# A GNN cell on one core: set-up reordered over the queues, and the last stores on two queues

## Chip, cores and metric

One core of a Trainium2 chip. The metric is device time in microseconds (us) of one execution of the kernel.

## The reference

One step of a gated graph cell over 512 graphs of 50 nodes, with 128 features, in float32:

```python
hidden = emb[items]                                   # (512, 50, 128), emb (12501, 128)
input_in  = A[:, :, :n] @ (hidden @ w_in.T + b_in) + b_iah
input_out = A[:, :, n:] @ (hidden @ w_out.T + b_out) + b_oah
gi = concat(input_in, input_out) @ w_ih.T + b_ih      # split in i_r, i_i, i_n
gh = hidden @ w_hh.T + b_hh                           # split in h_r, h_i, h_n
resetgate = sigmoid(i_r + h_r)
inputgate = sigmoid(i_i + h_i)
newgate = tanh(i_n + resetgate * h_n)
out = newgate + inputgate * (hidden - newgate)
```

The indices lie in a larger range than the table and are clamped to it; negative ones count from its end.

## The kernel before

**Work.** The 512 graphs are taken in 64 chunks of 8 (400 nodes each), two chunks making one of 32 pairs k. GpSimd gathers the rows of emb of a chunk into h_nat with four indirect DMAs (line 280), in a ring of four buffers; the row numbers are in idx_all, 64 partitions for each of two row groups s. SyncE loads a pair of A with eight DMAs (load_A, lines 212 to 219) into A_sq, two buffers, in squares of 32 x 32 with 25 used; the unused columns have to be zero, apart from slots for row sums and a column of ones. VectorE sums the rows of A (sum_rows, line 425), puts the sums in the slots (put_hi, put_lo) and turns all squares at once (turn_A, line 451) into AT. TensorE turns the gathered rows (line 597, ps_h), multiplies them with A (aggregate, line 611, ps_u), and forms the gates: products of the combined weights C with h and u, each in a high and a low float32r part (gate, line 621), and rows for the biases (add_rows, line 628). ScalarE makes the high parts, the sigmoids and the tanh, VectorE the low parts and the elementwise steps. VectorE turns the result of a pair (line 459) into oT, and SyncE stores it with four DMAs (store, lines 237 to 242), each of 32 partitions.

**Order.** Each engine has its own program, written out by hand, and its instructions run in order; semaphores join them. The loop `chunks` (line 192) calls each engine's step for the first four chunks, a hardware loop over the middle, and the last four. DMAs of SyncE and of ScalarE stand in the program of the engine and are issued in that order.

**Set-up.** SyncE: items (line 210), two biases (225, 226), a wait for A_zeroed (227), load_A(0), two biases, load_A(1), a bias, then after rows_zeroed the two rows of bg_rows (234, 235); all seven biases count on biases_in. ScalarE: the four weight loads (288 to 291), a first Sigmoid (294) with its table load, then copies of the turned weights (w_ihT, 297 and 298), and the high parts of C. VectorE: clears warm, items_f (372), both A_sq (375), ones_rows, b_rows and bg_rows (377 to 379), puts the ones (381 to 386), builds `used` (392), then works the items out: add V where negative (399, 401), clamp (406). The items lie as 32 pairs in partitions and 800 items each (line 60). TensorE turns them in 8 transposes (line 569) and VectorE casts them into idx_all (409); idx_made releases GpSimd's gathers and then lo_rows and hi_rows are built (414 to 420). Then VectorE runs sum_rows(0), put_hi, put_lo and turn_A(0) (461 to 465), waits for rows_zeroed and biases_in (468, 469), builds b_rows (473, 474), C_lo (478, 481), sum_rows(1), and the splits of h and u of chunk 0, and last v_lo, v_mask and v_rows (507 to 511), which set setup_done. TensorE: items (569), nine transposes of weights (576 to 578), the C products ps_r and ps_z (633, 634), row_sum_rows (585, 587; it needs b_rows and bg_rows), transpose_h(0) (597), aggregate(0) (611), and then the steps; the first gate of chunk 0 that needs v_rows is ps_r in line 621, behind setup_done (line 655). GpSimd: ident (260, 262), the four buffers h_nat cleared (266), then the gathers.

## Time and profile before

| | us |
|---|---|
| median of 3 runs (lowest, highest) | 488.51 (487.69, 489.38) |
| the profiled execution | 486.68 |
| its span | 484.9 |
| busy: TensorE, VectorE, GpSimd, ScalarE | 459.7, 385.6, 260.9, 215.5 |

The span is from the first to the last event that the profile holds, and the execution's own time has 1.8 us more around it. Times in rows are from the span's start. A busy TensorE is one with matmuls in flight. The chain of waits follows the work that ended last back to what released it. A row of the timeline gives start, duration (of all merged instructions together), engine, line, operation, tiles and their shapes, and in brackets how long the engine sat idle before it and what released it; SPq and ACTq are DMA issues of SyncE and ScalarE.

### The profile page before, as it was taken

The page shows a single profiled execution, that of the slowest core. Times are in us where ns is not written, and L with a number is a line of the kernel's source. Part 1 is how long each engine was busy: PE and PEld are TensorE (multiplying, and loading weights), DVE is VectorE, ACT ScalarE, POOL GpSimd, SP SyncE. Part 2 cuts the span into 40 slices and gives each one's busy share as a digit, 9 for nine tenths or more (in the row PEclk, how much of TensorE's full clock was granted, in tenths as well). Part 3 has the DMA queues.
Part 4 walks back from the last instruction along what each step waited for, and adds up shares of the span by engine and source line. Part 5 has one row for each costly group of instructions (what it writes and reads, how often), then busy time and mean ns, then how long its engine had stood idle before and what let it go on. Part 6 is the DMA issues. An engine that isn't in the chain of part 4 may idle for free.

```text
span 484.9 us, 11012 instructions
## 1 busy us (share of the span) xinstructions
PE 459.7 (95%) x3419; PEld 427.0 (88%) x3419; DVE 385.6 (80%) x639; ACT 215.5 (44%) x424; POOL 260.9 (54%) x266
## 2 busy tenths in 40 slices
PE   3389999999999999999999999999999999999993
PEld 2169999999999999999999999999999999999992
DVE  5447888888888898888888988888888888888873
ACT  2125444544454445444544544454445444544441
POOL 3776555655655565556555655565556556555000
PEclk9999999999999999999999999999999999999998
DMA  4533555554555555455555554455555544554222
GB/s 98 76 56 58 87 84 87 84 83 72 77 86 86 86 81 84 74 79 82 87 82 87 84 81 78 72 86 85 84 84 83 83 74 76 87 86 68 34 35 34
DMA packets 218193, 37.49 MB, mean 77 GB/s; under 512 B 213538, under 2 KB 215076, under 8 KB 218180
## 3 DMA queue, kind: packets, MB, share of 16 engines
q1 hardware_dynamic: 208900, 23.47, 35.3%
q0 software_dynamic: 8192, 13.15, 12.8%
q10 hardware_dynamic: 1088, 0.72, 0.5%
q8 instruction: 5, 0.08, 0.1%
q14 instruction: 8, 0.07, 0.0%
HBM read 27.85 MB, written 13.11 MB: 84 GB/s over the span
## 4 chain that ended last, share of the span: by engine, by line
PE 93%; SPq 3%; DVE 2%; DMA 0%; issue 0%; ACT 0%; DVEq 0%
PE ps_z L621 22%; PE ps_r L621 22%; PE ps_in L621 17%; PE ps_u L611 11%; PE ps_hn L621 7%; PE ps_h L597 6%; PE ps_r L628 5%; SPq L217 3%; PE ps_z L628 2%; PE ps_in L628 1%; PE ps_in L585 1%; SPq L223 0%; DMA bg_rows<-in_L_rec_b_hh_dram 0%; DVE A_sq L375 0%; PE ps_in L587 0%
## 5 line engine op out<-in xcount | busy, mean ns | idle before, releaser
L280 POOL DMA_INDIRECT h_nat<-in_L_rec_emb_dram,idx_all x256 | 258.4, 1009 | 184.3 <-PE ps_u L611 113.5
L351 ACT ACTIVATE r_sb<-ps_r 128x400 f32<-128x400 f32 x64 | 32.3, 505 | 163.7 <-PE ps_r L628 163.7
L531 DVE SCALAR_TENSOR_TENSOR t_sb<-ps_hn,bhn_sb,r_sb 128x400 f32<-128x400 f32 x64 | 40.6, 634 | 48.0 <-ACT r_sb L351 46.1
L611 PE MATMUL ps_u<-AT,h_nat 64*128 64x100 f32 x1024 | 74.7, 272 | 0.0
L611 PEld LDWEIGHTS ps_u<-AT,h_nat 64*128 64x128 f32 x1024 | 69.6, 190 | 0.3 <-issue 0.3
L502 DVE TENSOR_TENSOR u_lo<-ps_u,u_hi 128x800 fp32r<-128x800 f32 x64 | 62.8, 981 | 1.3 <-ACT u_hi L328 1.3
L328 ACT ACTIVATE u_hi<-ps_u 128x800 fp32r<-128x800 f32 x64 | 53.5, 835 | 1.1 <-PE ps_u L611 1.1
L358 ACT ACTIVATE n_sb<-p_sb 128x400 f32<-128x400 f32 x64 | 34.5, 539 | 42.7 <-DVE p_sb L539 42.7
L547 DVE TENSOR_TENSOR e_sb<-d_sb,z_sb 128x400 f32<-128x400 f32 x64 | 37.0, 577 | 18.5 <-ACT z_sb L363 18.5
L621 PE MATMUL ps_in<-u_hi,C_hi 128*128 128x400 f32 x128 | 50.9, 397 | 0.0
L363 ACT ACTIVATE z_sb<-ps_z 128x400 f32<-128x400 f32 x64 | 32.3, 504 | 31.1 <-PE ps_z L621 31.1
L621 PE MATMUL ps_r<-u_hi,C_hi 128*128 128x400 f32 x128 | 44.2, 345 | 1.5 <-DVE v_rows L511 1.5
L628 PE MATMUL ps_r<-rs_bd,v_rows 64*128 64x200 f32 x128 | 44.4, 347 | 0.0
L628 PE MATMUL ps_z<-rs_bd,v_rows 64*128 64x200 f32 x128 | 44.3, 346 | 0.0
L621 PE MATMUL ps_z<-u_lo,C_hi 128*128 128x400 f32 x128 | 44.3, 346 | 0.0
L621 PE MATMUL ps_z<-u_hi,C_hi 128*128 128x400 f32 x128 | 44.3, 346 | 0.0
L621 PE MATMUL ps_r<-u_hi,C_lo 128*128 128x400 f32 x128 | 44.3, 346 | 0.0
L621 PE MATMUL ps_r<-u_lo,C_hi 128*128 128x400 f32 x128 | 44.1, 345 | 0.0
L621 PE MATMUL ps_in<-u_lo,C_hi 128*128 128x400 f32 x128 | 44.1, 345 | 0.0
L621 PE MATMUL ps_z<-u_hi,C_lo 128*128 128x400 f32 x128 | 44.1, 344 | 0.0
L621 PE MATMUL ps_in<-u_hi,C_lo 128*128 128x400 f32 x128 | 43.8, 342 | 0.0
L539 DVE TENSOR_TENSOR p_sb<-ps_in,t_sb 128x400 f32<-128x400 f32 x64 | 36.8, 575 | 4.1 <-PE ps_in L621 0.2
(100 smaller groups left out, 1048.8 us busy)
## 6 DMA issues: line engine op xcount, KB each, us to landing
out_dram<-oT SPq DMA_DIRECT2D x128, 100.0 KB
A_sq<-in_r_A_dram SPq DMA_DIRECT2D x256, 39.1 KB
h_nat<-in_L_rec_emb_dram,idx_all POOLq DMA_INDIRECT x256, 3.1
w_ih_sb<-in_L_rec_w_ih_dram ACTq DMA_DIRECT2D x1, 384.0 KB, 3.5
w_hh_sb<-in_L_rec_w_hh_dram ACTq DMA_DIRECT2D x1, 192.0 KB, 3.4
items_sb<-in_r_items_dram SPq DMA_DIRECT2D x1, 100.0 KB, 2.6
w_in_sb<-in_L_rec_w_in_dram ACTq DMA_DIRECT2D x1, 64.0 KB, 3.4
w_out_sb<-in_L_rec_w_out_dram ACTq DMA_DIRECT2D x1, 64.0 KB, 3.3
```

The lines of the kernel that those rows point to most:

```text
L280: pool.indirect_dma_start(out=h_nat[j][:, t, :], out_offset=None, in_=emb, in_offset=bass.IndirectOffsetOnAxis(ap=idx_all[:, at:at + 1], a ...
L328: act.activation(dst, src, ACT.Copy).then_inc(u_hi_made, 1)
L351: act.activation(r_sb[par][:, :], ps_r[:, 0:CT], ACT.Sigmoid).then_inc(r_made, 1)
L358: act.activation(n_sb[par][:, :], p_sb[par][:, :], ACT.Tanh).then_inc(n_made, 1)
L363: act.activation(z_sb[par][:, :], ps_z[:, 0:CT], ACT.Sigmoid).then_inc(z_made, 1)
L502: dve.tensor_tensor(dst, src, hi, ALU.subtract).then_inc(u_lo_made, 1)
L531: dve.scalar_tensor_tensor(out=t_sb[par][:, :], in0=ps_hn[:, 0:CT], scalar=bhn_sb[:, 0:1], in1=r_sb[par][:, :], op0=ALU.add, op1=ALU.mult) ...
L539: dve.tensor_tensor(p_sb[par][:, :], ps_in[:, 0:CT], t_sb[par][:, :], ALU.add).then_inc(p_made, 1)
L547: dve.tensor_tensor(e_sb[par][:, :], d_sb[par][:, :], z_sb[par][:, :], ALU.mult).then_inc(e_made, 1)
L611: last = pe.matmul(u[:, g], h_nat[j][rows, g, :], A_of, start=True, stop=True)
L621: last = pe.matmul(psum[:, 0:CT], w, x, start=first and n == 0, stop=ends and n == len(products) - 1, skip_group_check=True)
L628: return pe.matmul(psum[:, s * CT // 2:s * CT // 2 + CT // 2], v_rows[rows, g * H:g * H + H], rs_bd[j // 2][rows, j % 2 * CT // 2:j % 2 * ...
```

## The change

SyncE issues the items, and then both loads of A, each behind a zero fill of its own buffer; the fill of A_sq[1] is done by GpSimd. The seven biases are issued by ScalarE behind the weights. The items are loaded with four graphs in each of 128 partitions, are worked out there, and four transposes of 128 columns bring the numbers for both row groups, which VectorE casts in two instructions. Of items_f only the unused columns are filled. The clears of b_rows and ones_rows stand behind that cast, b_rows is built ahead of sum_rows(0), and ScalarE makes v_hi ahead of place_rows(0). The last pair's four stores are issued two by SyncE and two by ScalarE.

```diff
--- before.py
+++ after.py
@@ -57,7 +57,7 @@
 
 
     out_pairs = out.rearrange("(k b) i f -> k (b i) f", b=2 * CB).rearrange("k (tb t) (hq h) -> k hq t tb h", t=SQ, h=SQ)
-    items_rows = items.rearrange("(k b) i -> k (b i)", b=2 * CB)
+    items_rows = items.rearrange("(p g) i -> p (g i)", g=CTILES)
 
     ctx = ExitStack()
     with ctx:
@@ -96,9 +96,10 @@
         v_mask = sb("v_mask", [128, G * H])
         v_rows = sb("v_rows", [128, G * H], fp32r)
         warm = sb("warm", [128, 1])
-        items_sb = sb("items_sb", [NP, 2 * CT], i32)
-        items_f = sb("items_f", [NP, PTILES, 4, SQ])
-        items_neg = sb("items_neg", [NP, 2 * CT])
+
+        items_sb = sb("items_sb", [128, CTILES * N], i32)
+        items_f = sb("items_f", [128, CTILES, 2, 2 * SQ])
+        items_neg = sb("items_neg", [128, CTILES * N])
         idx_all = sb("idx_all", [128, B // 2], u32)
 
 
@@ -134,7 +135,8 @@
 
         warm_zeroed = sem("warm_zeroed")
         items_zeroed = sem("items_zeroed")
-        A_zeroed = sem("A_zeroed")
+        A_zeroed = [sem(f"A_zeroed{i}") for i in range(2)]
+        ones_put = sem("ones_put")
         rows_zeroed = sem("rows_zeroed")
         ones_step = sem("ones_step")
         h_zeroed = sem("h_zeroed")
@@ -153,6 +155,7 @@
         rows_done = sem("rows_done")
         v_hi_made = sem("v_hi_made")
         C_hi_made = sem("C_hi_made")
+        b_rows_step = sem("b_rows_step")
         b_rows_made = sem("b_rows_made")
         v_step = sem("v_step")
         setup_done = sem("setup_done")
@@ -202,6 +205,11 @@
         def number(c):
             return isinstance(c, int)
 
+        def store_square(eng, k, hq):
+
+            rows = out_pairs[bass.ds(k, 1), hq, :, :, :].rearrange("k t tb h -> (k t) tb h")
+            eng.dma_start(rows, oT[hq * SQ:hq * SQ + SQ, :, :]).then_inc(out_stored, 16)
+
         block = ctx.enter_context(nc.Block())
 
 
@@ -218,28 +226,15 @@
                                          A_squares[bass.ds(k, 1), s, q, :, :, d, :].rearrange("k i n j -> (k i) n j"))\
                               .then_inc(A_loaded[at_pair], 16)
 
-            def load_column(at, b):
-                with nc.allow_non_contiguous_dma(reason="a bias, once, a feature on each partition"):
-                    sp.dma_start(at, b.rearrange("(g p) -> p g", p=128)).then_inc(biases_in, 16)
-
-            load_column(b_sb[:, 0:1], b_in)
-            load_column(b_sb[:, 1:2], b_out)
-            sp.wait_ge(A_zeroed, 1)
-            load_A(0, 0)
-            load_column(b_sb[:, 2:3], b_iah)
-            load_column(b_sb[:, 3:4], b_oah)
-            load_A(1, 1)
-            load_column(bhn_sb[:, 0:1], b_hh[2 * H:3 * H])
-            sp.wait_ge(rows_zeroed, 1)
-            sp.dma_start(bg_rows[0:1, :], b_ih.rearrange("(o k) -> o k", o=1)).then_inc(biases_in, 16)
-            sp.dma_start(bg_rows[1:2, 0:2 * H], b_hh[0:2 * H].rearrange("(o k) -> o k", o=1)).then_inc(biases_in, 16)
+            for k in range(2):
+                sp.wait_ge(A_zeroed[k], 1)
+                load_A(k, k)
 
             def store(k):
 
                 sp.wait_ge(outT_done, k + 1)
                 for hq in range(4):
-                    rows = out_pairs[bass.ds(k, 1), hq, :, :, :].rearrange("k t tb h -> (k t) tb h")
-                    sp.dma_start(rows, oT[hq * SQ:hq * SQ + SQ, :, :]).then_inc(out_stored, 16)
+                    store_square(sp, k, hq)
 
             def step(c, m, j):
                 k, par = 2 * m + j // 2, j % 2
@@ -251,7 +246,9 @@
                     store(k - 1)
 
             chunks(sp, step)
-            store(NCH // 2 - 1)
+            sp.wait_ge(outT_done, NP)
+            for hq in range(2):
+                store_square(sp, NP - 1, hq)
             sp.wait_ge(out_stored, 64 * (NCH // 2))
 
 
@@ -262,11 +259,12 @@
             pool.affine_select(out=ident[:, :], in_=ident[:, :], compare_op=ALU.not_equal, fill=1.0,
                                base=0, pattern=[[-1, 128]], channel_multiplier=1).then_inc(ident_made, 1)
 
+            pool.memset(A_sq[1][:], 0.0).then_inc(A_zeroed[1], 1)
             for t in h_nat:
                 last = pool.memset(t[:], 0.0)
             last.then_inc(h_zeroed, 1)
 
-            pool.wait_ge(idx_made, 1)
+            pool.wait_ge(idx_made, 2)
 
             pool.wait_ge(h_zeroed, 1)
 
@@ -289,6 +287,17 @@
             act.dma_start(w_in_sb[:, :], w_in).then_inc(weights_in, 16)
             act.dma_start(w_out_sb[:, :], w_out).then_inc(weights_in, 16)
             act.dma_start(w_hh_sb[:, :, :], w_hh.rearrange("(g p) k -> p g k", p=128)).then_inc(weights_in, 16)
+
+            def load_column(at, b):
+                with nc.allow_non_contiguous_dma(reason="a bias, once, a feature on each partition"):
+                    act.dma_start(at, b.rearrange("(g p) -> p g", p=128)).then_inc(biases_in, 16)
+
+            for n, b in enumerate((b_in, b_out, b_iah, b_oah)):
+                load_column(b_sb[:, n:n + 1], b)
+            act.wait_ge(rows_zeroed, 1)
+            act.dma_start(bg_rows[0:1, :], b_ih.rearrange("(o k) -> o k", o=1)).then_inc(biases_in, 16)
+            act.dma_start(bg_rows[1:2, 0:2 * H], b_hh[0:2 * H].rearrange("(o k) -> o k", o=1)).then_inc(biases_in, 16)
+            load_column(bhn_sb[:, 0:1], b_hh[2 * H:3 * H])
 
             act.wait_ge(warm_zeroed, 1)
             act.activation(warm[:, :], warm[:, :], ACT.Sigmoid)
@@ -327,16 +336,15 @@
                 dst = u_hi[par][:, :, :].rearrange("p d (s t) -> p s d t", s=2)
                 act.activation(dst, src, ACT.Copy).then_inc(u_hi_made, 1)
 
-            place_rows(0, 0)
 
             act.wait_ge(C_done, 1)
             act.activation(C_hi[:, 0, :], ps_r[:, 0:G * H], ACT.Copy)
             act.activation(C_hi[:, 1, :], ps_z[:, 0:G * H], ACT.Copy).then_inc(C_hi_made, 1)
+            act.wait_ge(rows_done, 1)
+            act.activation(v_hi[:, :], ps_in[:, 0:G * H], ACT.Copy).then_inc(v_hi_made, 1)
+            place_rows(0, 0)
             copy_h(0, 0)
             split_u(0, 0)
-
-            act.wait_ge(rows_done, 1)
-            act.activation(v_hi[:, :], ps_in[:, 0:G * H], ACT.Copy).then_inc(v_hi_made, 1)
 
             def step(c, m, j):
                 k, par = 2 * m + j // 2, j % 2
@@ -364,35 +372,24 @@
 
 
             chunks(act, step)
+            act.wait_ge(outT_done, NP)
+            for hq in range(2, 4):
+                store_square(act, NP - 1, hq)
 
 
         @block.vector
         def _(dve):
             dve.memset(warm[:, :], 0.0).then_inc(warm_zeroed, 1)
-            dve.memset(items_f[:], SKIP).then_inc(items_zeroed, 1)
-
-            for par in range(2):
-                last = dve.memset(A_sq[par][:], 0.0)
-            last.then_inc(A_zeroed, 1)
-            dve.memset(ones_rows[:], 0.0).then_inc(ones_step, 1)
-            dve.memset(b_rows[:], 0.0)
+            dve.memset(A_sq[0][:], 0.0).then_inc(A_zeroed[0], 1)
             dve.memset(bg_rows[:], 0.0).then_inc(rows_zeroed, 1)
-
-            dve.wait_ge(A_zeroed, 1)
-            for par in range(2):
-                last = dve.memset(A_sq[par][:, :, 0, ONES:ONES + 1], 1.0)
-            last.then_inc(A_zeroed, 1)
-            dve.wait_ge(ones_step, 1)
-            dve.memset(ones_rows[:, :].rearrange("p (Q j) -> p Q j", j=SQ)[:, :, ONES:ONES + 1], 1.0).then_inc(ones_step, 1)
-
-
+            body = items_f[:].rearrange("p g e (q j) -> p (g e q) j", q=2)
+            dve.memset(body[:, :, PART:SQ], SKIP).then_inc(items_zeroed, 1)
 
             dve.wait_ge(ident_made, 2)
             squares = ident[:, :].rearrange("p (Q j) -> p Q j", j=SQ)
             dve.tensor_copy(used[:, 0:P2].rearrange("p (Q j) -> p Q j", j=PART), squares[:, :, 0:PART])
             dve.tensor_copy(used[:, P2:128].rearrange("p (Q j) -> p Q j", j=SQ - PART), squares[:, :, PART:SQ])\
                .then_inc(used_made, 1)
-            dve.wait_ge(items_zeroed, 1)
             dve.wait_ge(items_in, 16)
             neg = items_neg[:, :]
             given = items_sb[:, :]
@@ -400,14 +397,25 @@
             dve.wait_ge(items_step, 1)
             dve.tensor_tensor(neg, given, neg, ALU.add).then_inc(items_step, 1)
             dve.wait_ge(items_step, 2)
+            dve.wait_ge(items_zeroed, 1)
+            for e in range(2):
+                once = items_f[:, :, e, :].rearrange("p g (q j) -> p g q j", q=2)[:, :, :, 0:PART]
+                dve.tensor_scalar(once, neg.rearrange("p (g q j) -> p g q j", g=CTILES, q=2), 0.0, float(V - 1),
+                                  ALU.max, ALU.min).then_inc(items_step, 1)
+            for n in range(2):
+                dve.wait_ge(A_zeroed[n], 1)
+                dve.memset(A_sq[n][:, :, 0, ONES:ONES + 1], 1.0).then_inc(ones_put, 1)
+
+            dve.wait_ge(items_transposed, 1)
             for s in range(2):
-                body = items_f[:, :, 2 * s:2 * s + 2, 0:PART]
-                of_s = neg.rearrange("p (s n q j) -> p s n q j", s=2, n=PTILES, q=2)[:, s]
-                dve.tensor_scalar(body, of_s, 0.0, float(V - 1), ALU.max, ALU.min).then_inc(items_step, 1)
-
-            dve.wait_ge(items_transposed, 1)
-            dve.tensor_copy(idx_all[:, :].rearrange("p (k n) -> p k n", n=PTILES),
-                            ps_h[:, 0:B // 2].rearrange("p (n k) -> p k n", n=PTILES)).then_inc(idx_made, 1)
+                half = slice(s * HALF, s * HALF + HALF)
+                dve.tensor_copy(idx_all[half, :].rearrange("p (k x g) -> p k x g", x=2, g=CTILES),
+                                ps_h[half, 0:B].rearrange("p (g k s x) -> p s k x g", g=CTILES, s=2, x=2)[:, s])\
+                   .then_inc(idx_made, 1)
+            dve.memset(b_rows[:], 0.0).then_inc(b_rows_step, 1)
+            dve.memset(ones_rows[:], 0.0).then_inc(ones_step, 1)
+            dve.wait_ge(ones_step, 1)
+            dve.memset(ones_rows[:, :].rearrange("p (Q j) -> p Q j", j=SQ)[:, :, ONES:ONES + 1], 1.0).then_inc(ones_step, 1)
 
 
             low = squares[:, :, PART + 2:PART + 4]
@@ -458,14 +466,7 @@
                     dve.wait_ge(out_stored, 64 * k)
                 dve.transpose(oT[:, :, :].rearrange("p tb h -> p (tb h)"), o_sb[:, :]).then_inc(outT_done, 1)
 
-            dve.wait_ge(A_zeroed, 2)
-            sum_rows(0, 0, 0)
-            put_hi(0, 0)
-            put_lo(0, 0)
-            turn_A(0, 0)
-
-
-            dve.wait_ge(rows_zeroed, 1)
+            dve.wait_ge(b_rows_step, 1)
             dve.wait_ge(biases_in, 112)
             for d in range(2):
                 rows = b_rows[:, d, :].rearrange("p (Q j) -> p Q j", j=SQ)
@@ -473,6 +474,12 @@
                 dve.tensor_copy(sums, b_sb[:, d:d + 1].unsqueeze(2).to_broadcast([128, 4, RS]))
                 last = dve.tensor_copy(rows[:, :, ONES:ONES + 1], b_sb[:, 2 + d:3 + d].unsqueeze(2).to_broadcast([128, 4, 1]))
             last.then_inc(b_rows_made, 1)
+
+            dve.wait_ge(ones_put, 2)
+            sum_rows(0, 0, 0)
+            put_hi(0, 0)
+            put_lo(0, 0)
+            turn_A(0, 0)
 
             dve.wait_ge(C_hi_made, 1)
             dve.tensor_tensor(C_lo[:, 2, :], ps_hn[:, 0:G * H], C_hi[:, 2, :].bitcast(fp32), ALU.subtract)
@@ -565,9 +572,9 @@
 
             pe.wait_ge(items_step, 4)
             pe.wait_ge(used_made, 1)
-            for n in range(PTILES):
-                last = pe.transpose(ps_h[:, n * NP:n * NP + NP],
-                                    items_f[:, n, :, :].rearrange("p Q j -> p (Q j)"), ident[0:NP, 0:NP])
+            for g in range(CTILES):
+                last = pe.transpose(ps_h[:, g * 128:g * 128 + 128], items_f[:, g, :, :].rearrange("p e j -> p (e j)"),
+                                    ident[:, :])
             last.then_inc(items_transposed, 1)
 
             pe.wait_ge(weights_in, 64)
@@ -592,7 +599,7 @@
                 if not (number(c) and c < 1):
                     pe.wait_ge(hT_hi_made, c)
                 else:
-                    pe.wait_ge(idx_made, 1)
+                    pe.wait_ge(idx_made, 2)
                 for t in range(CTILES):
                     last = pe.transpose(ps_h[:, t * P2:t * P2 + ROWS], h_nat[j][0:ROWS, t, :], used[0:ROWS, 0:ROWS])
                 last.then_inc(hT_done, 1)
```

## Rows read from the trace of the kernel before

**Rows 1.** Windows of the loop: engines, granted clock, DMA share, GB/s.

```profile
60.00:460.00 400.00, 400.00 (x3043) 376.24 (x3041) 336.30 (x546) 189.81 (x374) 224.38 (x223) 1.00 0.51 80
```

**Rows 2.** Chain that ended last, first 45 us: start, us, what.

```profile
3.21 0.92 DVE A_sq L375
...
19.60 1.93 DMA bg_rows<-in_L_rec_b_hh_dram
...
26.58 1.00 PE ps_h L597 x4
...
30.47 0.99 DVE u_lo L502
...
33.09 1.91 PE ps_r L621 x9
...
39.34 0.42 PE ps_h L597 x4
```

**Rows 3.** Timeline, SyncE's queue: start, us, queue, line, tile, count.

```profile
1.20 0.41 SPq L223 DMA_DIRECT2D b_sb<-in_L_rec_b_in_dram  x1
...
4.14 5.98 SPq L217 DMA_DIRECT2D A_sq<-in_r_A_dram  x8
10.16 0.82 SPq L223 DMA_DIRECT2D b_sb<-in_L_rec_b_iah_dram  x1
...
11.50 7.00 SPq L217 DMA_DIRECT2D A_sq<-in_r_A_dram  x8
```

**Rows 4.** Issues of the first 45 us: KB, us to landing.

```profile
h_nat<-in_L_rec_emb_dram,idx_all POOLq DMA_INDIRECT x25, 3.3
...
w_hh_sb<-in_L_rec_w_hh_dram ACTq DMA_DIRECT2D x1, 192.0 KB, 3.4
items_sb<-in_r_items_dram SPq DMA_DIRECT2D x1, 100.0 KB, 2.6
```

**Rows 5.** Timeline, from the items to the first gather.

```profile
1.43 1.91 POOL L266 MEMSET h_nat<- 128x512 f32 x4
...
5.72 0.98 DVE L401 TENSOR_TENSOR items_neg<-items_sb,items_neg 32x800 f32<-32x800 int32 x1
...
7.47 1.03 PE L569 MATMUL ps_h<-ident,items_f 32*128 32x32 f32 x8 [7.47 <-DVE items_f L406]
...
8.54 0.42 DVE L409 CAST idx_all<-ps_h 128x256 uint32<-128x256 f32 x1 [1.17 <-PE ps_h L569]
...
9.90 1.14 POOL L280 DMA_INDIRECT h_nat<-in_L_rec_emb_dram,idx_all  x1 [6.56 <-DVE idx_all L409]
```

**Rows 6.** Timeline: weights, ScalarE's start, first sum over A, TensorE's idle.

```profile
2.28 0.46 ACTq L291 DMA_DIRECT2D w_hh_sb<-in_L_rec_w_hh_dram  x1
2.76 1.28 ACT L294 ACT_TABLE_LOAD   x1 [2.76 <-issue]
...
8.44 0.47 PE L576 MATMUL ps_r<-ident,w_ih_sb 128*128 128x128 f32 x1
...
11.58 1.65 PE L633 MATMUL ps_r<-w_ihT,w_in_sb 128*128 128x384 f32 x2 [0.96 <-ACT w_ihT L298]
...
12.45 0.99 DVE L425 TENSOR_REDUCE rs<-A_sq 128x32 f32<-128x800 f32 x1 [2.83 <-DMA A_sq<-in_r_A_dram]
...
13.93 1.25 DVE L451 STREAM_TRANSPOSE AT<-A_sq 128x1024 f32<-128x1024 f32 x1
...
22.09 2.92 PE L585 MATMUL ps_in<-w_ihT,b_rows 128*128 128x384 f32 x4 [7.58 <-DVE b_rows L474]
```

**Rows 7.** Windows around the landing of the weights: DMA share is next to last.

```profile
3.00:4.00 1.00, 0.00 (x0) 0.00 (x0) 0.84 (x2) 1.00 (x1) 0.34 (x1) 1.00 0.98 297
...
5.00:6.00 1.00, 0.00 (x0) 0.00 (x0) 0.96 (x6) 0.00 (x0) 0.00 (x0) 1.00 0.40 69
```

**Rows 8.** Timeline, the last pair's stores.

```profile
480.13 2.18 SPq L242 DMA_DIRECT2D out_dram<-oT  x4
```

**Rows 9.** Windows of the last pair's stores: DMA share is next to last.

```profile
481.00:484.00 3.00, 0.00 (x0) 0.00 (x0) 0.00 (x0) 0.00 (x0) 0.00 (x0) 0.66 0.87 136
```


## Prediction

> **What bounds the kernel now.** I read the windows of the loop first, then the chain of waits of the first 45 us, the timeline engine by engine there, and last the end of the kernel. In the loop TensorE is never idle: 400.00 us busy of 400 between 60 and 460 us, VectorE 336, GpSimd 224, DMA at 0.51 [rows 1]. Nothing in the change touches an instruction of that stretch, so a saving lies before the loop runs at its pace, or behind it. Before it, the first product of chunk 0 that needs everything (ps_r, line 621) starts at 33.09 [rows 2]. From there the chain stays on TensorE, so a microsecond taken off 33.09 is a microsecond off the end.
>
> Backwards from 33.09 the chain is TensorE from 22.09 on [rows 6], with u_lo and the split of v on VectorE at the end [rows 2]; it started at 22.09 because b_rows waited for the last bias, which SyncE issued at 19.60 and which had landed at 21.53 [rows 2]. That issue stood behind two sets of loads of A on the same queue, 4.14 to 10.12 and 11.50 to 18.50 [rows 3], and the first set stood behind three fills of 1,024 elements on VectorE, the last 0.92 us from 3.21 [rows 2]. TensorE had begun the weight products at 11.58 and stood idle for 7.58 us ahead of 22.09, from 14.51 on, for want of b_rows [rows 6]. That idle is the price of the queue order.
>
> **The change, part by part.**
>
> *Start of A.* SyncE loses all seven bias issues, and waits for one fill and not three. A fill and the gap behind it are 0.92 + 0.16 us [rows 2], so load_A(0) starts at 4.14 - 2 x 1.08 = 1.98. Its eight issues take 5.98 and the next eight, beside the gathers, 7.00 [rows 3]: they end at 7.96 and 14.96. A's last issue ended at 10.12 and the sum over A began at 12.45 [rows 3, 6], so landing is 2.33 behind: A(0) at 10.3, A(1) at 17.3. The fill of A_sq[1] moves to GpSimd: four fills of 512 elements took 1.91 there [rows 5], so 1,024 cost about 0.96, from 1.5 to 2.5; SyncE wants it at 7.96. Cost nothing, with 5.5 us of cover. The zeroing of h_nat then ends at 4.3, ahead of idx.
>
> *Biases on ScalarE's queue.* They follow w_hh, whose issue ends at 2.74 [rows 6]. A column alone took 0.41, one right behind A's backlog 0.82 [rows 3]: seven issues are 2.9 to 5.7 us, ending at 5.6 to 8.4; I take 5.6, as the 0.41 was seen while ScalarE's own issues ran beside it. Landing 1.93 from issue start [rows 2] or up to 2.33 gives 7.3 to 10.7. Queued behind them on ScalarE: the table load, 1.28 [rows 6], done by 7.2 to 9.9 with the warming activation; the first copy of w_ihT is wanted at 8.7 (below). The wait for rows_zeroed has its fill done by about 2.4 and costs nothing.
>
> *Items.* They land at 0.76 + 2.6 = 3.4 [rows 4]. Their operations now have 200 elements in 128 partitions, not 800 in 32. The add of 800 took 0.98 [rows 5]; a quarter of its streaming plus the same fixed part is about 0.36 (an estimate), the others about 0.22 each: done at 4.5. Four transposes of 128 columns come in place of eight of 32 (1.03 in all) [rows 5]; one takes 0.47 and the next follow at 0.21 (nine of the weights end 2.2 after 8.44, and the copies of w_ihT take the 0.9 up to 11.58) [rows 6], so 1.1. Then two casts of 256 elements, 0.42 [rows 5] and overlapping, 0.78: idx at 6.4. The first gather came 0.94 after the cast [rows 5], so 7.4 and not 9.90: 2.5 earlier. The moved clears of b_rows and ones_rows stand behind idx and end, with lo_rows, near 7.9. The fourth gather starts 4.05 after the first and lands 3.3 later [rows 4]: h of chunk 0 at 14.8, and chunk 1, four issues of 1.3 later, at 20.0.
>
> *TensorE.* It is free for the weights at 5.6, but are they there? w_hh landed at 2.28 + 3.4 = 5.7 [rows 4, 6]. Between 3 and 4 us the DMA share is 0.98, and A alone takes 0.40 [rows 7]. A now starts at 1.98: 0.40 of some 3 us, less what A had there before, is 0.9 us of work put among the weights. I take 6.5, with 5.7 and 7.5 as bounds. The transposes then start 1.9 us earlier than 8.44, and all that follows them on the slow pace keeps its length: w_ihT at 9.6, C products 9.7 to 12.6 (11.58 to 14.51 before), their two successors at once, since the biases are in b_rows at 8 to 11.2. From the start of that row-sum product to the first ps_r it was 33.09 - 22.09 = 11.0 us [rows 2, 6]. 12.6 + 11.0 = 23.6. On the way TensorE wants h at 12.6 + 4.5 = 17.1 (26.58 - 22.09) [rows 2, 6], which is there since 14.8, and A(0) turned by 18.1, there by 10.3 + 1.48 + 1.25 = 13.1 [rows 6]. VectorE must take the sum over A(1) before it can split h of chunk 0: 17.3 + 1.48 = 18.8, against hT_hi at 19.1 (the transposes of h end at 18.1, and ScalarE copies twice at 0.5). So that wait, next in line, hides with 0.3 us to spare, and up to 1 us more hides before u_lo is wanted. Setup: 33.1 - 23.6 = **9.5 us**, bounds 8.5 and 10.3 by the weights' landing.
>
> *The last stores.* Four issues take 2.18 [rows 8], one after the other; two queues would halve that. But from 481 to 484 the DMA engines are at 0.87 [rows 9]: 2.6 us of work in 3.0, so at most 0.4 can go in the drain, and interleaving two queues might also cost as much. Issue time alone would say 1.09. I take 0.3, nearest to the drain, bounds -0.4 and 1.1. The Trainium skill, "DMA: Bandwidth & Descriptors", section "Issuing engines are not separate DMA queues", says that issuing from several engines saves only the sequencer's issue time; by that this term would be 1.1 us, not 0.3.
>
> Sum: 9.5 + 0.3 = 9.8 us. The profiled execution took 486.68 with a span of 484.9, so it would become 476.9. The median shown, 488.51, is 1.83 above it; a change in a serial prologue shifts both alike, so the median becomes **478.7**.
>
> **The rivals.**
>
> *A. One shared issue path.* ScalarE's and SyncE's issues may not run side by side, and the 2.9 us of biases then push A back: A(0) issued by 10.9, A(1) by 17.9, landed at 20.2, summed at 21.7. Splitting h, u_lo and v follow in order: 0.57, then 33.09 - 30.47 = 2.62 [rows 2], ps_r at 24.9 to 25.0. That is 8.1 + 0.3 = 8.4 less: 480.1. For it: the column of 0.82 behind A [rows 3]. Against: the column of 0.41 at 1.20 [rows 3] ran while ScalarE issued weights, and was no longer. The same page, section "Queues, rings and completion order", says that the two engines own a row of rings each but no descriptor generator of their own; by that the time would be 480.1.
>
> *B. The clock rises inside the setup.* Four transposes took 1.00 us at 26.58 and 0.42 at 39.34 [rows 2], so TensorE worked at its slow pace, that of 1.2 GHz, until some point before 33.09, though the windows print a granted clock of 1.00 [rows 1, 7]. It had then worked since 22.09 with hardly a break, after 7.6 us of idle [rows 6]. Without that idle the rise may come sooner. Then A(1) decides: summed at 18.8, h split at 19.4, plus 2.62: ps_r at 22.0, a saving of 11.1 + 0.3 = 11.4: 477.1. Against: the stretch from 7.5 to 14.5 did not raise it, and 9 us from 22.09 did not. The Trainium skill, "TensorE: Matmul & The Clock Gate", section "What's actually happening", has throttled as the default and sustained activity as what lifts it; by that rule the gapless work from 9.7 on would lift it early and give 477.1.
>
> *C. Slower.* The same clock, the other way: TensorE's work from 5 to 23 us is thinner and comes with short idles, and if the clock stays at the slow pace into the loop, each us there costs half a us. To eat 9.8 us and 1.5 more it must stay slow for 22.6 us behind 23.6, until 46. Its price at 50 us is 13.2 - 9.8 = 3.4 more: 491.9. Against: from 9.7 on the work is longer and denser than the stretch that raised the clock before.
>
> *D. No change.* The wait of b_rows is replaced by an equal one: the bias pieces queue behind the weights on ScalarE's rings and land only near 20. That gives about 488. Against: the last weights land at 5.7, and DMA drops to a share of 0.40 then [rows 7].
>
> **How the numbers follow.** Forecast 0.58, A 0.19, B 0.15, C 0.03, D 0.03, and 0.02 for a mixture near A. The forecast's own bounds, 8.5 - 0.4 to 10.3 + 1.1, span 477.1 to 480.4; A with its issues at 0.5 each and a late landing goes to 481.2; B with a full tail saving to 476.3. A median of three moves by some 0.8 (487.69 to 489.38). The range is 476.1 to 481.4. A measurement of this kernel tells 0.3%, about 1.5 us, from no change. Faster by more: 0.58 + 0.19 + 0.15 + 0.02 = 0.94; within: D, 0.03; slower: C, 0.03.
>
> **What would show it.** After the change the row-sum product should start near 12.6, right behind the C products with no wait for b_rows, the first gather near 7.4, the weight transposes near 6.5, the first ps_r near 23.6, and the last ps_z minus the first ps_r should be as before. Issues of A around 2 to 16 us of clearly more than 6 and 7 us a set would show A; transposes of h at 0.42 for four ahead of ps_r, B. It is wrong if the chain there ends on A_sq's second load or on h_nat, if the weights land after 7.5, or if the drain of the last stores does not end near 484 - 9.5 - 0.3.

## The result, and the profile after

The changed kernel takes 482.36 us (median of 4 runs, 481.05 to 482.96) against 488.94 for the kernel before: a ratio of 0.9865, 95% interval 0.9835 to 0.9895, so 6.6 us less. Measured again beside other kernels it was 481.31, ratio 0.9846 (0.9819 to 0.9873). It is faster, as forecast, but by two thirds to three quarters of the 9.8 us, and the first median lies outside the range.

The chain of waits after, start and duration, first 50 us; the DMA row counts from the start of its issue, and the second fence is that issue in SyncE's timeline:

```profile
2.01 0.34 SPq L225
...
3.00 2.04 SPq L225
...
5.08 1.28 SPq L225
...
9.94 1.88 SPq L225
...
17.30 3.88 DMA A_sq<-in_r_A_dram
...
21.21 1.00 DVE rs L433
...
22.64 0.57 DVE hT_lo L500
23.20 0.90 DVE u_lo L509
...
25.06 0.63 DVE v_rows L518
...
25.73 3.37 PE ps_r L628 x9
...
35.41 1.65 PE ps_r L628 x9
```

```profile
17.30 0.99 SPq L225 DMA_DIRECT2D A_sq<-in_r_A_dram  x1
```

It does not pass through the biases or the row-sum product any more. It runs down SyncE's issues of A (the first set 2.01 to 9.90, the second 9.94 to 18.29), waits until 21.2 for the second set, and then goes through VectorE in its order: the sum over A(1), the split of h, u_lo, v_rows. The first ps_r is at 25.73 (33.09 before [rows 2], 23.6 forecast), and its nine products take 3.37 us and not 1.91. The second ps_r comes 9.68 us behind it; before it was 7.23, from 33.09 to 40.32.

The timeline after, where it answers to [rows 5, 6]:

```profile
1.43 0.94 POOL L262 MEMSET A_sq<- 128x1024 f32 x1
...
2.32 1.91 POOL L264 MEMSET h_nat<- 128x512 f32 x4
...
2.43 1.88 DVE L390 COPY used<-ident 128x100 f32<-128x100 f32 x1
...
3.30 1.13 DVE L396 TENSOR_SCALAR items_neg<-items_sb 128x200 f32<-128x200 int32 x1
...
6.35 0.47 PE L583 MATMUL ps_r<-ident,w_ih_sb 128*128 128x128 f32 x1
...
6.53 0.87 DVE L412 CAST idx_all<-ps_h 64x256 uint32<-64x256 f32 x2 [1.16 <-PE ps_h L576]
...
8.34 1.14 POOL L278 DMA_INDIRECT h_nat<-in_L_rec_emb_dram,idx_all  x1 [4.10 <-DVE idx_all L412]
...
8.64 0.18 DVE L474 COPY b_rows<-b_sb 128x12 f32<-128x12 f32 x1
...
9.49 1.65 PE L640 MATMUL ps_r<-w_ihT,w_in_sb 128*128 128x384 f32 x2 [0.96 <-ACT w_ihT L307]
...
12.21 2.38 PE L592 MATMUL ps_in<-w_ihT,b_rows 128*128 128x384 f32 x4
...
14.52 0.91 PE L594 MATMUL ps_in<-bg_rows,ones_rows 2*128 2x384 f32 x2
...
15.45 0.64 PE L604 MATMUL ps_h<-used,h_nat 122*128 122x122 f32 x4
...
21.09 1.05 PE L604 MATMUL ps_h<-used,h_nat 122*128 122x122 f32 x4 [3.93 <-DMA h_nat<-in_L_rec_emb_dram,idx_all]
```

The weight transposes start at 6.35, the C products at 9.49, the row-sum product directly behind them near 12.2, with b_rows ready since 9.0. That part is as forecast. The other rows are not. VectorE's two copies into `used` last until 4.3, so the indices and the first gather (8.34) are 0.9 us late. TensorE turns h of chunk 0 at 15.45 and multiplies it with A until 17.2, then stands still for 3.9 us until the gather of chunk 1 is in.

Windows after (TensorE busy is the first figure behind the comma; granted clock, DMA share and GB/s stand last):

```profile
17.00:19.00 2.00, 0.16 (x4) 0.00 (x0) 0.44 (x1) 1.04 (x2) 1.39 (x3) 1.00 0.52 77
19.00:21.00 2.00, 0.00 (x0) 0.00 (x0) 0.00 (x0) 0.00 (x0) 1.69 (x2) 0.97 0.57 84
21.00:23.00 2.00, 1.05 (x4) 0.69 (x4) 1.72 (x4) 0.83 (x2) 1.39 (x3) 0.50 0.47 74
...
29.00:31.00 2.00, 2.00 (x20) 1.97 (x20) 0.00 (x0) 0.00 (x0) 1.63 (x2) 0.50 0.47 71
31.00:33.00 2.00, 2.00 (x17) 1.90 (x15) 0.80 (x2) 1.23 (x2) 1.46 (x2) 0.96 0.53 83
```

TensorE works 0.16 us between 17 and 21; the granted clock then falls from 1.00 to 0.50, that is to 1.2 GHz, and rises near 31.

The span fell from 484.9 to 480.2, 4.7 us. The pieces: first ps_r 7.36 earlier; chunk 0 longer by 9.68 - 7.23 = 2.45; from the second ps_r to the last ps_z 436.90 against 436.92; from there to the end 7.89 against 7.66. -7.36 + 2.45 - 0.02 + 0.23 = -4.70. (Single executions of one kernel on one chip differ by up to 4.3 us. The profiled one before, 486.68, lies 2.3 under its median, the one after, 481.95, 0.4 under its own: the medians are the measure of the gain, and this sum tells where it goes.)

### The profile page after: what moved, and what is told of

Its sections match the earlier page's. It is cut to its first block, busy times and chain, and to the rows that moved or that the text cites. A ratio compares the mean times of both kernels' runs of the same rounds, so it can differ in the third digit from the quotient of the medians.

```text
span 480.2 us, 11005 instructions
## 1 busy us (share of the span) xinstructions
PE 459.8 (96%) x3415; PEld 427.8 (89%) x3415; DVE 384.9 (80%) x639; ACT 215.6 (45%) x424; POOL 262.6 (55%) x267
## 4 chain that ended last, share of the span: by engine, by line
PE 93%; SPq 3%; DVE 2%; DMA 1%; issue 0%; ACT 0%; DVEq 0%
PE ps_r L628 22%; PE ps_z L628 22%; PE ps_in L628 17%; PE ps_u L618 10%; PE ps_hn L628 7%; PE ps_h L604 5%; PE ps_r L635 5%; SPq L225 3%; PE ps_z L635 2%; PE ps_in L635 2%; DMA A_sq<-in_r_A_dram 1%; DVE oT L467 0%; DVE rs L433 0%; DVE A_sq L383 0%; DVE u_lo L509 0%
## 5 line engine op out<-in xcount | busy, mean ns | idle before, releaser
L604 PE MATMUL ps_h<-used,h_nat 122*128 122x122 f32 x256 | 37.7, 270 | 3.9 <-DMA h_nat<-in_L_rec_emb_dram,idx_all 3.9
```

Source lines behind the costliest of these rows:

```text
L604: last = pe.transpose(ps_h[:, t * P2:t * P2 + ROWS], h_nat[j][0:ROWS, t, :], used[0:ROWS, 0:ROWS])
```

## The experiments

Theory 1: VectorE's wait for the second set of A, ahead of chunk 0's splits, sets the first ps_r. Theory 2: the gather of chunk 1 sets it. Theory 3: the clock's fall in TensorE's idle lengthens chunk 0. Times are medians; ratios are to the kernel before.

**The biases alone** (the kernel before, with all seven biases on ScalarE and b_rows ahead of sum_rows(0)).

```diff
-            load_column(b_sb[:, 0:1], b_in)
...
             load_A(0, 0)
-            load_column(b_sb[:, 2:3], b_iah)
...
+            for n, b in enumerate((b_in, b_out, b_iah, b_oah)):
+                load_column(b_sb[:, n:n + 1], b)
```

> The kernel before, with one part of the change: the seven biases on ScalarE's queue behind the weights, and b_rows built ahead of sum_rows(0). Theory (the biases' place in SyncE's queue was the whole wait; the rest of the change only moves waits that are then covered by A and the gathers): the row-sum product starts near 14.5, the first ps_r near 25.5, and the time is 481 to 483, about that of the whole change. Rival (the earlier items and fills carry a good part): the first ps_r near 27 to 28 and the time 484 to 485.

Measured: 481.89, ratio 0.9865 (0.9839 to 0.9892), the first ps_r at 26.06. The whole gain is in this one part. In this kernel A still waits for all three fills:

```profile
4.14 6.80 SPq L217 DMA_DIRECT2D A_sq<-in_r_A_dram  x8
...
21.59 0.99 DVE L424 TENSOR_REDUCE rs<-A_sq 128x32 f32<-128x800 f32 x1 [2.46 <-DMA A_sq<-in_r_A_dram]
```

The sum over A(1) begins at 21.59, against 21.21 in the changed kernel, which starts to load A 2.13 us earlier. So that earlier start, on which the forecast counted in full, brings 0.4 us.

**The biases back on SyncE** (the changed kernel with its other parts, and sum_rows(0) ahead of b_rows again).

> The changed kernel with the seven biases back on SyncE, at their places among the loads of A, and sum_rows(0) ahead of b_rows again. Theory (the biases are the gain): the last bias lands near 20, the row-sum product starts near 20.3, the first ps_r near 31, and the time is 485.5 to 487.5, so that items, fills and stores alone are worth 2 us. Rival (they are worth half of the gain): 484 or less.

Measured: 487.69, ratio 0.9990 (0.9968 to 1.0013); first ps_r at 33.74. The other parts show no gain alone, less than the 2 us expected. A starts 2 us earlier, but its first set takes 1.8 us longer to issue than the 5.98 of the kernel before [rows 3], and the last bias, behind both sets, is issued at 20.14 and not 19.60:

```profile
2.15 7.80 SPq L225 DMA_DIRECT2D A_sq<-in_r_A_dram  x8
```

**The sum over A(1) behind v_rows.**

```diff
-            sum_rows(1, 0, 1)
-            put_hi(1, 1)
-            put_lo(1, 1)
...
                                      in1=v_mask[:, :], op0=ALU.mult, op1=ALU.add).then_inc(setup_done, 1)
+            sum_rows(1, 0, 1)
+            put_hi(1, 1)
+            put_lo(1, 1)
```

> The changed kernel, with sum_rows(1), put_hi and put_lo behind v_rows on VectorE in place of ahead of the split of h. Theory 1 (the wait for the second load of A, which stands ahead of chunk 0's splits on VectorE, sets the first ps_r at 25.7): u_lo starts near 18.1, v_rows ends near 20.7, and the first ps_r starts near 23, now held by TensorE's own wait for the gather of chunk 1 (21.1); the kernel is 2 to 3 us faster than the changed kernel, about 479.7. Theory 2 (the gather of chunk 1, or the clock, sets it): the first ps_r stays within 0.5 us of 25.7 and the time near 482.4. The clock: TensorE still idles from 17.2 to 21.1, so the granted clock still falls to 0.5 near 21 in either theory.

Measured: 477.63, ratio 0.9784 (0.9756 to 0.9811). The timeline of this kernel:

```profile
18.47 0.99 DVE L506 TENSOR_TENSOR u_lo<-ps_u,u_hi 128x800 fp32r<-128x800 f32 x1 [0.16 <-ACT u_hi L337]
...
20.42 0.62 DVE L515 SCALAR_TENSOR_TENSOR v_rows<-v_hi,hi_rows,v_mask 128x384 fp32r<-128x384 f32 x1
...
20.94 0.94 PE L604 MATMUL ps_h<-used,h_nat 122*128 122x122 f32 x4 [3.38 <-DMA h_nat<-in_L_rec_emb_dram,idx_all]
...
22.68 0.54 PE L628 MATMUL ps_r<-u_hi,C_hi 128*128 128x400 f32 x1
```

u_lo and v_rows come 4.6 us earlier than in the changed kernel, and the transposes of chunk 1, held by its gather, are now what is late. Theory 1 holds for the first ps_r, theory 2 describes the next wait. The gain over the changed kernel (4.7 us to its first median, 3.7 to its second) was more than the 2 to 3 us expected: the clock still falls at 21 but is up again by 24.4, and the second ps_r comes 7.93 us behind the first, at 30.61.

**The fill of A_sq[1] back on VectorE,** behind the cast of the indices.

```diff
-            pool.memset(A_sq[1][:], 0.0).then_inc(A_zeroed[1], 1)
...
+            dve.memset(A_sq[1][:], 0.0).then_inc(A_zeroed[1], 1)
```

> The changed kernel, with the zero fill of A_sq[1] on VectorE behind the cast of the indices, so that GpSimd clears h_nat 0.9 us earlier. Theory (VectorE's copies into used, 1.88 us each in the trace after, wait for GpSimd's fills): the copies end near 3.4 and not 4.3, the first gather starts near 7.4 and not 8.34, the transposes of chunk 1 near 20.2; the first ps_r does not move, since the second load of A holds it, and the time is within 0.5 us of 482.4. Rival (the copies wait for something else): they still end near 4.3 and the first gather stays at 8.3.

Measured: 480.90, ratio 0.9849 (0.9822 to 0.9875). The timeline:

```profile
2.43 0.99 DVE L389 COPY used<-ident 128x100 f32<-128x100 f32 x1
2.50 0.94 DVE L390 COPY used<-ident 128x28 f32<-128x28 f32 x1
...
7.46 1.14 POOL L277 DMA_INDIRECT h_nat<-in_L_rec_emb_dram,idx_all  x1 [4.11 <-DVE idx_all L407]
```

The copies end at 3.4, with GpSimd's fills, and the gathers start 0.9 us earlier. That the first ps_r would not move was wrong in this run (24.88): A's second set was summed at 20.32. Over the profiled runs in which the second set is loaded beside the gathers and summed as it lands, that time varies from 19.9 to 22.1, so 0.9 us there is not shown to be the edit's. The time is 1.5 us under the first median of the changed kernel, outside the 0.5 expected, and within 0.5 of the second, 481.31: no gain is shown.

**The clock held** by five products that nothing reads.

```diff
             pe.wait_ge(C_split, 1)
+            for _ in range(5):
+                pe.matmul(ps_z[:, 0:G * H], w_out_sb[:, :], w_ihT[:, 1, :], start=True, stop=True)
```

> The changed kernel, with five more float32 products of 128 columns by 384 into ps_z behind the wait for C_split, whose result nothing reads (a later product starts ps_z anew): they fill TensorE's idle from 17.4 to about 21. Theory 3 (idle of 3.9 us is what lets the clock fall, and the fall costs chunk 0 about 2.4 us): the granted clock stays at 1.00 past 21, the stretch from the first to the second ps_r is near 7.2 and not 9.7, and the time is 1.5 to 2.5 us less, about 480. If TensorE's second idle, from 22 to 25.7, lets it fall as well, the gain is smaller. Rival (the clock falls whatever TensorE does there): no gain, or a loss of up to 0.5 us.

Measured: 481.21, ratio 0.9844 (0.9804 to 0.9883). The windows of this kernel:

```profile
19.00:21.00 2.00, 2.00 (x8) 1.08 (x7) 0.32 (x1) 0.00 (x0) 1.70 (x2) 1.00 0.53 83
...
23.00:25.00 2.00, 0.48 (x3) 0.14 (x1) 1.93 (x4) 0.00 (x0) 1.69 (x2) 1.00 0.53 84
25.00:27.00 2.00, 1.80 (x5) 1.79 (x6) 1.78 (x3) 0.00 (x0) 1.39 (x3) 0.56 0.40 62
```

With the first idle filled the clock stays at 1.00 past 21, and falls in the second idle (0.48 us busy of 2, 23 to 25). From the first to the second ps_r it is 8.7 us. The median is 1.2 us under the first of the changed kernel and 0.1 under the second, so the 1.5 to 2.5 us expected are not there.

**The clock held twice,** with four more such products ahead of the wait for setup_done.

> The changed kernel with the five extra products of the run that held the clock once, and four more into ps_z between ps_hn and the wait for setup_done of chunk 0, whose result nothing reads either: both idles of TensorE ahead of the first ps_r are filled. Theory 3 (the fall of the clock in these idles is what stretches chunk 0, by 2.4 us): the granted clock stays at 1.00 throughout, the first ps_r still starts when v_rows is made, near 25.3, and the second follows 7.2 us later, not 8.7 (one idle filled) or 9.7 (none): the time is 2 to 2.5 us under the changed kernel, near 479.3. Rival (chunk 0 is long for another reason, a late copy of h of chunk 1 or the sums): the clock stays up and the distance stays above 8.5 us.

Measured: 480.38, ratio 0.9806 (0.9783 to 0.9829). In the profiled execution the clock rose and fell earlier (TensorE waited 2.38 us for the first gather), so the extra products ran slowly and pushed the first ps_r to 27.32; but it started at full clock, and the second followed at 34.72, 7.4 us later:

```profile
17.00:19.00 2.00, 2.00 (x18) 1.80 (x17) 0.44 (x1) 0.90 (x2) 1.39 (x3) 0.50 0.48 71
...
21.00:23.00 2.00, 2.00 (x5) 1.14 (x4) 1.57 (x4) 0.00 (x0) 1.39 (x3) 0.62 0.48 84
...
25.00:27.00 2.00, 2.00 (x9) 1.21 (x8) 1.97 (x4) 0.57 (x2) 1.70 (x2) 1.00 0.51 78
27.00:29.00 2.00, 2.00 (x11) 1.73 (x10) 0.42 (x1) 0.00 (x0) 1.39 (x3) 1.00 0.42 66
```

So the long chunk 0 is the clock's: its length follows the granted clock, with the same work in it. How much of the kernel's time that is, is less clear: the median is 0.9 to 2.0 us under the two of the changed kernel, the extra products themselves held up the first ps_r, and the interval of the ratio overlaps that of the changed kernel's second measurement.

**One store queue** (the last four stores on SyncE), twice.

```diff
-            sp.wait_ge(outT_done, NP)
-            for hq in range(2):
-                store_square(sp, NP - 1, hq)
+            store(NP - 1)
```

> The changed kernel, with the last pair's four stores all on SyncE's queue again. Theory (the drain is set by the DMA engines, not by issue): the stretch from the last matmul to the end of the span stays between 7.5 and 8.0 us, as it was 7.66 before and 7.89 after; the time is within 0.3 us of the changed kernel, 482.1 to 482.7. Rival (issue time is what the second queue saves): the stretch grows by 1.1 us and the time to 483.5.

> The changed kernel with the last pair's stores on SyncE alone, again, now beside the changed kernel on one chip. Theory (the second queue buys nothing, since the DMA engines are the limit in the drain, and costs about 0.3 us): the stretch behind the last matmul is 7.5 us against 7.8, and the time is equal to that of the changed kernel within 0.5 us. Rival (the 1.4 us between the two medians so far is the stores'): this kernel is faster by 1 us or more.

> The changed kernel unaltered, beside the next on one chip. Expected as first measured: ratio 0.9865, the stretch from the last matmul to the end 7.8 to 7.9 us.

Measured: 480.92, ratio 0.9833 (0.9809 to 0.9858), which is 1.4 us under the changed kernel where 0.3 at most was expected; on a second chip 481.80, ratio 0.9854 (0.9822 to 0.9887), beside 0.9846 for the changed kernel, which is no difference. From the start of the last sigmoid to the end the profiles show 7.5 to 7.6 us in the six kernels with one queue, that before among them, and 7.8 to 7.9 in the nine with two. The four issues take 2.18 us on one queue and 1.01 on two, but the last store ends no sooner. In the profiles the second queue costs some 0.3 us and saves none; the medians are too coarse to show it.

**Without the bias columns,** to see why load_A(0) is issued slowly. This kernel leaves five bias columns out and has zeros in their place.

> The changed kernel without the five bias columns: b_in, b_out, b_iah, b_oah and the last third of b_hh are left out of the computation, b_sb and bhn_sb are zeros, and b_rows waits for the two rows of bg_rows only. Asked: why load_A(0) took 7.9 us of issue from 2.01 and not 6.0. Theory (the weights' traffic holds it back): the third and fourth issue still take 1.3 to 2 us each and load_A(0)'s issue ends within 0.5 us of 9.9. Rival (ScalarE's bias issues share the path): it ends near 8.5 or earlier, and the first sum over A starts near 11.8 and not 13.2.

Measured: 481.10 (one run). load_A(0)'s issue ended at 9.48, its third and fourth issue took 1.72 and 1.28 us, and the first sum over A began at 12.31. The first set took 7.47 us, 0.4 less than the 7.89 of the changed kernel, which is 1.9 over the kernel before. That is not clear of the spread: with the columns and the same start the set took 7.35 to 8.14 us. The runs with the biases moved say more. With none on ScalarE and the start at 2.15 it took 7.80; with the start at 4.14 and all seven on ScalarE 6.80; in the kernel before, with that start and none there, 5.98. So the early start costs about 1.8 us and ScalarE's bias issues up to 0.8, one profile each. That it is the weights' traffic which an early start meets (a DMA share of 0.98 between 3 and 4 us [rows 7]) is argued, and no run moved the weights alone.

**The gathers behind the second set of A.**

```diff
             pool.wait_ge(h_zeroed, 1)
+            pool.wait_ge(A_loaded[1], 128)
```

> The changed kernel with GpSimd's gathers held back until the second set of A has landed. Asked: why the second set lands 3.9 us behind its last issue and not 2.3. Theory (the gathers' DMAs share the engines with it): load_A(1) is issued in 6.0 to 6.5 us, and its sum begins within 2.5 us of the last issue, near 18.5. Rival (A's own queue is what is slow): its sum still begins near 21. The kernel as a whole is slower, by the wait of the first gather, some 10 us.

Measured: 489.09 (one run). The chain of this kernel:

```profile
9.73 0.87 SPq L225
...
15.67 3.26 DMA A_sq<-in_r_A_dram
```

```profile
15.67 0.98 SPq L225 DMA_DIRECT2D A_sq<-in_r_A_dram  x1
```

Without gathers beside it the second set is issued in 6.93 us (9.73 to 16.66, against 8.35; 6.0 to 6.5 were expected) and summed at 18.96, 2.31 behind its last issue (against 2.92). So the gathers cost the second set 2.0 us. From the end of the first set's issue to the second sum it is 9.3 us here and 10.4 to 12.2 in the profiled runs with gathers beside the set.

Why did the second set take 8.35 us in the changed kernel and 7.00 in the kernel before, with gathers beside it in both? Before, the two bias columns stood between the sets. Counted from the end of the first set's issue to the end of the second's, it was 8.38 us before (10.12 to 18.50, the columns included) and 8.39 after (9.90 to 18.29, without them). The first issue of the second set took 0.34 us behind the columns and 1.88 without them. Before:

```profile
11.50 0.34 SPq L217 DMA_DIRECT2D A_sq<-in_r_A_dram  x1
```

So taking the columns out from between the sets did not bring the second set forward. What holds SyncE's issues at that pace, no run shows.

**Three edits together:** late sum, fill on VectorE, one store queue.

> The changed kernel with three edits together: sum_rows(1) behind v_rows, the fill of A_sq[1] on VectorE behind the cast, the last stores on one queue. If the three causes add up: v_rows is made near 20.2, TensorE then waits only for the gather of chunk 1 (20.2), the first ps_r is near 22.0 and the tail from the last matmul to the end 7.5 us; about 1.2 us less than with the late sum alone, 476.4. If the gather, or the clock, that falls in the same idle, eats it: 477.5.

Measured: 476.30, ratio 0.9750 (0.9724 to 0.9777), the time expected if they add up, though its interval overlaps that of the late sum alone. The first ps_r is at 21.12, but mostly at half clock, and the second only at 29.85.

**And the idle filled with chunk 0's own work,** on top of these three: for chunk 0 the products of ps_r go ahead of the transposes of chunk 1.

```diff
-                if more:
+                first = number(c) and c < 1
+                if more and not first:
                     transpose_h(c + 1, m + (j + 1) // RING, (j + 1) % RING)
...
-                if number(c) and c < 1:
-                    pe.wait_ge(setup_done, 1)
...
                 gate(ps_r, 0, of_u + of_h, ends=False)
+                if first:
+                    transpose_h(c + 1, m + (j + 1) // RING, (j + 1) % RING)
+                    pe.wait_ge(setup_done, 1)
```

> The three edits, and on TensorE, for chunk 0 alone, the products of ps_hn and ps_r ahead of the transposes of chunk 1, with the wait for setup_done behind ps_r (only the rows need v_rows). Theory 3 (the clock falls because TensorE idles while it waits for the gather of chunk 1): the idle of 3.5 us is broken into pieces of under 2 us, the granted clock stays at 1.00, the nine products of ps_r take 1.7 us from near 19.3, and the second ps_r starts near 27.5 against 30.6 with the late sum alone: 3 us less than the three edits, about 473.5. Rival (the order doesn't matter, the clock falls anyway): 475 to 476.

Measured: 473.62, ratio 0.9696 (0.9668 to 0.9723), the fastest kernel of this study, 8.7 us under the first median of the changed one. Its timeline and windows:

```profile
18.28 0.45 PE L622 MATMUL ps_r<-u_hi,C_hi 128*128 128x400 f32 x1 [0.32 <-DVE u_lo L500]
...
19.40 0.62 DVE L509 SCALAR_TENSOR_TENSOR v_rows<-v_hi,hi_rows,v_mask 128x384 fp32r<-128x384 f32 x1
...
20.06 0.64 PE L598 MATMUL ps_h<-used,h_nat 122*128 122x122 f32 x4
```

```profile
17.00:19.00 2.00, 1.51 (x7) 1.20 (x8) 1.76 (x4) 0.21 (x1) 1.70 (x2) 1.00 0.58 87
19.00:21.00 2.00, 2.00 (x17) 1.64 (x17) 1.93 (x4) 0.26 (x1) 1.58 (x2) 1.00 0.48 74
```

ps_r runs at full clock while TensorE would have waited for the gather, and the second ps_r is at 27.06. The 2.7 us gained over the three edits hold both the work moved into the idle and the clock kept up; no run separates them.

## Why the prediction was wrong in size, and where it was right

**What bounds the kernel before: right.** The queue order of the biases was the wait; moved alone, it gives the whole gain.

**TensorE's set-up: right within 0.4 us.** Row-sum product forecast at 12.6, seen at 12.2; biases not in the way.

**The step that failed: the landing of the second set of A,** "landing is 2.33 behind: A(0) at 10.3, A(1) at 17.3". It was summed at 21.2, 3.9 us late, and the chain ends on that load, which the prediction had named as a sign that it is wrong. Three terms were mis-sized. The issue of load_A(0) took 7.89 us and not 5.98: it now starts while the weights come in, and with that start it took 7.80 also where ScalarE issued no bias. The issue of the second set took 8.35 and not 7.00: I carried the 7.00 over and dropped the columns ahead of it, and dropping them brought nothing (8.38 from end to end before, 8.39 after). Its landing took 2.92 and not 2.33, a lag I had from the first set, beside whose landing only the first two gathers were issued: without gathers it is 2.31. 1.9 + 1.4 + 0.6 = 3.9. The forecast left this wait 0.3 us to spare against hT_hi, so it decided, and the late sum gave the time back. Rival A had the same victim, with ps_r at 25.0. Its mechanism, one path for both engines' issues, holds in part at most: ScalarE's seven issues ran beside A's, 0.24 to 0.53 us each, and A's first set was up to 0.8 us longer for them and not 2.9.

**What each miss was worth.** The span fell by 4.7 and not 9.8 us. Of the 5.1 between, 2.1 are this landing (ps_r at 25.73 and not 23.6), 2.45 the clock in chunk 0, and 0.5 the stores.

**Items: 0.9 us late,** the first gather at 8.34 and not 7.4. I costed the fill on GpSimd at nothing, asking only when SyncE wants it. It pushed the clears of h_nat to 2.3 to 4.2, into VectorE's copies of `used` (0.19 us before, 1.88 after); with the fill away, both end at 3.4. The Trainium skill, "SBUF — State Buffer", section "Who interferes with whom", says that a Vector copy in a two-port mode and GpSimd lock each other out for a whole instruction. The trace agrees that the copies wait for GpSimd, ending with its last fill at 4.3 and 3.4; but they waited through several fills in a row, and that the copies were in that mode no trace here shows.

**The clock: not in the forecast, half in rival B.** It did rise inside the set-up, near 14.4, after TensorE had worked on products since 9.5 (the two products of bg_rows took 0.91 us against 1.64 before). B's time then assumed A(1) at 17.3 and went with it. What neither it nor rival C had is the fall: TensorE, now early, idles 3.9 us for the gather of chunk 1, the granted clock falls to 0.50, and chunk 0 costs 2.45 us more. The prediction said that a microsecond taken off the first ps_r is one off the end; 7.36 off it gave 4.7. It put that gather at 20.0 and gave it no wait. By its own schedule TensorE would have wanted it at about the same time: 12.6, and from there the 7.4 us that lay before between the row-sum product (22.09) and these transposes:

```profile
29.48 1.07 PE L597 MATMUL ps_h<-used,h_nat 122*128 122x122 f32 x4
```

With the clock up since 14.4 TensorE came at 17.2 and the gather at 21.1, and the cover was gone. In medians, holding the clock gave between 0.1 and 2.0 us. C's sign (clock lost behind set-up) was right, its size 2.45 and not over 11.

**The stores: -0.2 to -0.3 us and not +0.3,** inside the stated bounds. The issues did get 1.2 us shorter, but the end did not come sooner; with the DMA share at 0.87 there [rows 9], that the DMA engines set the drain is likely, and not shown by a run. The 1.1 us that the prediction drew from the Trainium skill ("DMA: Bandwidth & Descriptors", section "Issuing engines are not separate DMA queues") the trace does not bear out.

## What to carry to other kernels

Where a wait is taken off the path, list each wait left behind it, with the time of its releaser in the new schedule, under the traffic that it will then meet: a landing time taken beside a quiet queue does not hold beside a busy one. TensorE, where it runs ahead into an idle, may lose its clock there; fill the idle with work that is ready, as ps_r was, before looking for a faster load. A fill given to another engine costs what it delays there.

## What was not expected of the hardware

The granted clock reads 1.00 in the windows of the first 14 us, also where transposes run at the slow pace (0.21 us apart for 128 columns, where later 122 take 0.11); it shows the fall near 21, and not the first rise. In the profiles of one and the same kernel the clock behaved in two ways: it rose near 14.4 and fell near 21 in the first; in the second the first two C products, from 9.37, already took 0.91 us and not 1.65, and the clock fell between 14 and 17, in a wait of 2.82 us for the first gather. Its ten runs lie between 480.07 and 482.96; that the clock makes this spread was not tested.
